# Smaller early chunks, fewer gathers ahead of the first x1, and a later split of the edges, in a CIN layer on 8 cores

## What was changed

The ten chunks have 16, 16, four times 24 and four times 32 rows, where there were nine of 16, 24, 24 and six times 32. GpSimd issues eight gathers (six of chunk 0 and two of chunk 1) and then waits for chunk 0's x1 sum; before, it issued fourteen, the last five of them each behind a wait for a shifted group of fields. The gathers left over follow in the slots of the first tiles. The first split chunk is chunk 4 instead of 2. TensorE turns chunk 0's x0 after its contractions, and ScalarE copies it after the relu. The slots of the next chunk's work and the load of the last layers' weights move.

```diff
-WHOLE = 2
+WHOLE = 4
...
-CHUNK_ROWS = [2 * TR] + [3 * TR] * 2 + [4 * TR] * 6
+CHUNK_ROWS = [2 * TR] * 2 + [3 * TR] * 4 + [4 * TR] * 4
...
-FIRST_PACE = (5, 5, 5, 4, 4, 4, 4, 4, 4, 4)
+AT_ONCE = 2
+FIRST_PACE = (7, 5, 5, 5, 4, 4, 4, 4, 4)
 PACE = 3
 POOL_AT = (0, 2, 4, 6)
 
-MLP_AFTER = 4
+MLP_AFTER = 5
 
 def gathered_by(t):
 
-    return min(GATHER0[NQ], GATHER0[2] + sum(FIRST_PACE[:t]) + PACE * max(0, t - len(FIRST_PACE)))
+    return min(GATHER0[NQ], GATHER0[1] + AT_ONCE + sum(FIRST_PACE[:t]) + PACE * max(0, t - len(FIRST_PACE)))
...
-LATE = {0: 10, 1: 10, 2: 6}
+LATE = {0: 13, 1: 12, 2: 10, 3: 8, 4: 2}
...
-            free = GATHERS[1] - GROUPS
-            gather(0, GATHER0[1] + free)
-            for g in range(GROUPS):
-
-                pool.wait_ge(picked, g + 1)
-                gather(GATHER0[1] + free + g, GATHER0[1] + free + g + 1)
+            gather(0, gathered_by(0))
             pool.wait_ge(x1_sum, 1)
...
             for g in range(KEPT):
                 keep_tile(g)
-            keep_x0(0)
             for i in range(EARLY_PIECES, NEXT_PIECES):
                 high_w2(i)
             relu_x1(0)
+            keep_x0(0)
             for i in range(NEXT_PIECES, PIECES):
                 high_w2(i)
...
-            turn_x0(0)
             pe.wait_ge(w1_sum, 1)
             for e in range(KT):
                 contract(0, e)
+            turn_x0(0)
             for t in range(NT):
```

## What the kernel has to compute

```python
e = jnp.stack([tbl_f[ids[:, f]] for f in range(39)], axis=1)      # 2048 x 39 x 16
def _cin_layer(x0, xk, W, b):
    out = jnp.einsum('bhd,bmd,shm->bsd', xk, x0, W) + b[None, :, None]
    return jax.nn.relu(out)
x1 = _cin_layer(e, e, W1, b1)          # S1 = 128
x2 = _cin_layer(e, x1, W2, b2)         # S2 = 128
z = concatenate([x1.sum(-1), x2.sum(-1)], -1)
h = relu(concatenate([z, dense_ctx], 1) @ W_top1 + b_top1)
h = relu(h @ W_top2 + b_top2)
y = h @ W_top3
```

## Baseline

| what | before |
|---|---|
| time, median of 3 runs | 335.74 us (332.5 to 359.62) |
| time of the profiled execution | 332.94 us |
| its span, slowest core (core 4) | 331.1 us |
| spans of cores 0 to 7 | 326.7, 329.2, 330.0, 326.2, 331.1, 329.7, 328.8, 329.7 us |
| TensorE busy | 311.8 us (94%) |
| VectorE / ScalarE / GpSimd busy | 266.1 / 257.7 / 223.1 us |
| TensorE busy in 0 to 12.7 us | 11.17 us |
| TensorE busy in 12.7 to 23.6 us | 7.36 of 10.9 us |
| TensorE busy in 35 to 66 us | 25.2 of 31 us |
| TensorE busy in 90 to 270 us | 176.9 of 180 us |
| contractions (line 771) | 98 matmul records, 45.0 us busy |
| gathers (line 412) | 88, 1046 ns each |

### One profiled run, no edit

How to read it: one execution, slowest core, us unless ns; L and a number is a source line. 1 busy time by engine, 2 the same in 40 slices (tenths; PEclk the granted TensorE clock), 3 DMA queues, 4 the chain that set the end, 5 groups by cost and what they waited for, 6 DMA issues and landing times.

```text
span 331.1 us, 5041 instructions; the slowest of 8 cores (326.2 to 331.1 us)
## 1 busy us (share of the span) xinstructions
PE 311.8 (94%) x1336; PEld 233.6 (71%) x1336; DVE 266.1 (80%) x647; ACT 257.7 (78%) x927; POOL 223.1 (67%) x220
## 2 busy tenths in 40 slices
PE   8959699699999999999999999999999999999976
PEld 3637467578676777776777677777777777887855
DVE  3439977997996897789888898789978987868881
ACT  1329569569888988898889987998889888948841
POOL 6765749877988898997998789855445554413540
PEclk9998999989999999999999999999999999999997
DMA  7714140025006505101500150024000000000000
GB/s 200 234 15 113 29 112 24 6 47 135 5 19 151 190 5 136 47 3 37 146 3 4 26 158 3 3 59 121 0 2 0 2 0 2 0 2 1 1 0 0
DMA packets 12032, 16.86 MB, mean 51 GB/s; under 512 B 2875, under 2 KB 7258, under 8 KB 11876
## 3 DMA queue, kind: packets, MB, share of 16 engines
q1 hardware_dynamic: 9188, 15.88, 16.7%
q0 software_dynamic: 2816, 0.67, 2.6%
HBM read 15.30 MB, written 1.23 MB: 50 GB/s over the span
## 4 chain that ended last, share of the span: by engine, by line
PE 60%; ACT 19%; DVE 14%; issue 5%; another core or an unknown queue 1%; POOL 0%; DVEq 0%; POOLq 0%
PE ps L869 15%; PE ps L873 13%; PE ps L870 13%; ACT ps L559 9%; ACT lanes L559 7%; PE ps L771 7%; DVE lanes L684 5%; PE ps L834 3%; DVE pair L591 3%; DVE lanes L679 3%; DVE pair_low L598 2%; PE ps L816 1%; ACT x1h L491 1%; PE ps L847 1%
## 5 line engine op out<-in xcount | busy, mean ns | idle before, releaser
L559 ACT ACTIVATE ps<-ps,x 128x128 f32<-128x128 f32 x484 | 134.2, 401 | 19.0 <-PE ps L873 17.4
L869 PE MATMUL ps<-w2h,x1h 128*128 128x512 f32 (+1 forms) x320 | 143.2, 448 | 4.1 <-DVE lanes L679 1.7
L873 PE MATMUL ps<-w2h,x1l 128*128 128x512 f32 (+1 forms) x320 | 125.0, 391 | 0.4 <-DVE x1l L622 0.4
L684 DVE SCALAR_TENSOR_TENSOR lanes<-ps,x,lanes 128x128 f32<-128x128 f32 x412 | 115.2, 341 | 12.5 <-PE ps L873 8.3
L870 PE MATMUL ps<-w2l,x1h 128*128 128x512 f32 (+1 forms) x320 | 124.8, 390 | 0.0
L559 ACT ACTIVATE lanes<-ps,x 128x128 f32<-128x128 f32 x352 | 102.7, 426 | 15.0 <-PE ps L873 14.0
L412 POOL DMA_INDIRECT emb<-table,rows x88 | 92.1, 1046 | 26.7 <-issue 14.3
L679 DVE TENSOR_TENSOR lanes<-ps,lanes 128x512 f32<-128x512 f32 x121 | 82.0, 683 | 21.0 <-ACT ps L559 19.5
L442 POOL TENSOR_TENSOR lanes<-lanes 128x512 f32<-128x512 f32 (+2 forms) x93 | 85.8, 923 | 9.4 <-DVE lanes L679 2.5
L432 POOL TENSOR_TENSOR lanes<-lanes 128x512 f32<-128x512 f32 x32 | 44.2, 1382 | 57.6 <-DVE lanes L679 40.5
L869 PEld LDWEIGHTS ps<-w2h,x1h 128*128 128x128 f32 x320 | 60.8, 190 | 29.1 <-issue 10.5
(11 more groups left out here) (54 smaller groups left out, 128.0 us busy)
## 6 DMA issues: line engine op xcount, KB each, us to landing
fac<-fields SPq DMA_DIRECT2D x30, 234.0 KB
fac<-fields SPq DMA_DIRECT2D x10, 175.5 KB
w2x<-w SPq DMA_DIRECT2D x3, 512.0 KB
mlps<-mlp SPq DMA_DIRECT2D x1, 1410.0 KB, 9.1
emb<-table,rows POOLq DMA_INDIRECT x88
fields<-emb SPq DMA_DIRECT2D x18, 53.6 KB
w2x<-w SPq DMA_DIRECT2D x1, 580.5 KB
x0f<-fields SPq DMA_DIRECT2D x6, 78.0 KB
```

Of the source, the lines that this page charges most:

```text
L559: scale = act.activation(to[:, at], bank[:, at], ACT.Copy, scale=x0[:, t, m:m + 1])
L684: fma = dve.scalar_tensor_tensor(out=to[:, at], in0=bank_at(t, n)[:, at], scalar=x0[:, t, m:m + 1], in1=to[:, at], op0=ALU.mult, op1=ALU.add)
L869: pe.matmul(dst, hi, w2h[:, w], start=True, stop=False)
L873: pe.matmul(dst, lo, w2h[:, w], start=False, stop=True).then_inc(bank_full, 1)
```

## Measured

The kernel now needs 2.8% more time.

The changed kernel takes 341.7 us (341.33 to 342.06, four runs). The kernel before takes 334.12 us as the median of four runs (332.48, 332.5, 335.74 and 359.62). In single runs, 359.62 us for one, the cores of one half of the chip were slowed at a lower clock whatever the kernel; medians hold such runs, ratios leave them out, and where too few others were left no interval is given. The ratio is 1.0277 (341.7 to 332.5 us), with an interval of 1.0252 to 1.0302: the changed kernel is slower, by 2.8%, where 329.5 us had been forecast.

A forecast was written before the change was run, and what follows sets the result against it. TensorE was taken to bound the kernel, busy 311.8 of 331.1 us. The terms -3 - 2.8 + 0.4 + 1 gave -4.4 us on the profiled execution, slightly more on the median; predicted 329.5 us, 325 to 334 eight times in ten.

The forecast's parts named there:

- The step on chunks 1 and 2: In chunks 1 and 2, smaller chunk 1 and chunks 2 and 3 unsplit halve TensorE's waits for split halves and products: 2.8 us.
- The term for the fixed cost of one more chunk: On VectorE and ScalarE, one more chunk has a fixed cost, of which 1 us was put on the path.
- The step on the start: At chunk 0's start, removing five waiting gathers and turning x0 later brings slow cores within about 1 us of core 0: 3 us.
- The step on the cover: Chunk 1's last gather ends near 24.4 us instead of 22.0; multiplies moving three banks, about 2.1 us, just cover it.
- The sum: Over the whole kernel, the terms give -4.4 us on the profiled execution, slightly more on the median; 329.5 us predicted.
- The other side: Cover too thin: chunk 1's factors 3 to 5 us late, repeated at chunks 2 and 3; 342.7 us; slower by over 2%: 0.04.

## Looking back

### Why the prediction was wrong

The forecast was 329.5 us, the time is 341.7. The main cause is the choice of chunks with the slots that go with it: two chunks of two tiles in a row, then four of three tiles. With early gathers, the late split and the late turn of x0 in both, the changed chunks took 341.15 us and those of before 331.1 us, a cost of about 10 us. Stage by stage, over the eight cores, this is 3.3 to 5.6 us in tiles 2 to 4, 4.7 us in tiles 5 to 15 (99.5 against 104.2), and 0.4 us in tiles 16 to 30. The two kernels also differ in how many gathers come early and in when the last layers' weights are loaded; the gathers act on the start of tile 2, and that is 1.2 us earlier with the changed chunks (47.3 against 48.5 us on the slowest cores), so it is not they that cost the time. The load was not tested alone.

**The step on chunks 1 and 2: a smaller chunk 1 and two chunks without the split take away half of TensorE's waits for split halves and for products of the factors, 2.8 us.** This is the step that failed, and with the wrong sign. It joined two things. The lost split was right and too small: alone, with x0 turned later, it made the kernel 1.2% faster (331.1 us), tiles 2 to 4 went to 28.0 us on all cores, and putting the split back into the changed kernel took it to 344.62 us. The smaller chunk 1 was wrong. A chunk is also the time in which the next one is prepared. With chunk 1 of two tiles and its successor of 24 rows, all seven multiplies and contractions are placed in the last eight banks of tile 3, where a chunk of three tiles gives them twenty banks. Tile 3 took 16.2 to 18.4 us, against 10.2 us for the same tile with only the split and the turn changed. A part of that is only moved, as tile 4 took 7.7 us instead of 10.2; the three tiles together took 31.3 to 33.6 us instead of 28.0. With ten banks instead of eight for this work tile 3 took 13.4 to 16.4 us; whether a still earlier slot would save the second short chunk was not run. In the timeline of core 3 of the changed kernel:

```profile
59.45 4.65 DVE L587 TENSOR_TENSOR pair<-fac 117x384 f32<-117x384 f32 x3
59.78 1.27 POOL L433 TENSOR_TENSOR lanes<-lanes 128x512 f32<-128x512 f32 x1
61.24 1.13 POOL L413 DMA_INDIRECT emb<-table,rows  x1 [0.18 <-POOL lanes L433]
61.63 1.62 PE L767 MATMUL ps<-pair,w1c 117*128 117x384 f32 x2 [2.90 <-DVE pair L587]
62.40 1.27 POOL L443 TENSOR_TENSOR lanes<-lanes 128x512 f32<-128x512 f32 x1
...
68.67 0.55 DVE L587 TENSOR_TENSOR pair<-fac 117x384 f32<-117x384 f32 x1
```

Three multiplies took 4.65 us (2.04, 0.55 and 2.22), the first and the third of them beside GpSimd's additions, where one of the same size took 0.55 us later on. TensorE waited 2.90 us for them. The clock, in tile 3 of cores 0 and 3 of the changed kernel (columns as in the windows of the result):

```profile
54.68:70.84 16.16, 12.80 (x49) 8.42 (x50) 13.94 (x28) 8.90 (x34) 12.78 (x13) 1.00 0.17 36
55.70:74.11 18.41, 15.50 (x50) 10.34 (x50) 13.83 (x28) 8.96 (x34) 12.99 (x13) 0.81 0.26 64
```

So the placement itself took the tile to 16.2 us, at a granted clock of 1.00, and the fall of the clock behind the wait added up to 2.2 us: 17.2 us at 0.90 on core 5, 18.4 us at 0.81 on the other six. That two-input VectorE work and GpSimd's reads exclude each other is what the Trainium skill states in SBUF — State Buffer, section "Who interferes with whom". The profiled execution of the changed kernel agrees on all eight cores: the 85 multiplies of 384 columns that overlap none of GpSimd's additions took 0.54 to 0.55 us each, the 139 that overlap one took 0.54 to 2.24 us, 1.06 in the mean. How much of tile 3's length this makes was not tested, as no kernel here was run without GpSimd's additions.

**The term for the fixed cost of one more chunk, 1 us on the path.** Mis-sized. Ten chunks with one short and no shift took 337.91 us, nine took 331.1. It is not the number of VectorE's instructions: fourteen more of them, in chunks of four tiles, cost 0.65 us for each seven. Most of it is placement: with the next chunk's work 6 banks later in three more of its chunks, the same kernel took 333.86 us. The 2.8 us that are left to 331.1 lie mostly in tiles 16 to 30 (134.6 against 132.0 us) and are open. In the changed kernel tiles 5 to 15 are 4.5 us longer on the slowest core. Of these 2.1 us are more work of TensorE: 104 rows instead of 96 are prepared there, 24 of them without the split. At 0.86 and 0.65 us for a whole edge at 32 and 24 rows, and 0.23 and 0.18 us for each of the three split products, I estimate 1.9 us for it. The other 2.5 us are idle time. The chunk of tiles 13 to 15, which prepares the first one of 32 rows, had no shift; with one of 6 banks those tiles went from 30.3 to 28.9 us and the time from 341.7 to 340.08 us. So 1.4 us is placement there, and about 1 us of the idle time is open.

**The step on the start: the slow cores come to within 1 us of the early ones, 3 us off the slowest.** The mechanism was right and the worth wrong. All eight cores began tile 0 at 19.8 to 20.1 us, where three had begun at 23.6 to 26.0. But a core that starts late waits less for chunk 1: before, two of these three had a tile 1 of 13.2 us, while core 2, which started at 20.5, had one of 18.8. So the start of tile 2 on the last core was 48.3 us before and 48.4 after. The premise that the spans differ as the starts do was read from two cores; core 2 with its early start had a span of 330.0 us, the second longest. GpSimd's waits on TensorE do not make the late starts: with twelve unguarded gathers two cores began at 25.9 us.

**The step on the cover: the multiplies move by three banks, 2.1 us, which covers the later gathers.** The move was right and the delay wrong. On core 0 VectorE was ready for the factors 2.2 us later, at 32.83 us. The last gather, though, was to end at 24.4 us instead of 22.0, four gathers at 1.30 us behind the x1 sum. They ran 2.1 us apart and ended at 27.05 us (26.8 on core 3), two of them having taken 1.8 us instead of 1.0. The chunk went out at 29.4 us instead of 23.55, and VectorE waited 5.33 us for its factors instead of 1.03. The cover was for 2.4 us, and the chunk was 5.9 us later. With the gathers issued at once tile 1 fell from 18.0 to 19.5 us to 12.2 us. On the last core to reach tile 2 the late gathers cost 1.1 us in the end (48.4 against 47.3 us), because the early ones cost nearly as much in the start: 341.7 us with late gathers, 341.15 with early ones. Alone in the kernel before they cost 1.0% (338.39 us).

**The sum.** Its terms give -4.4 us, which is 328.5 us on the profiled execution (332.94) and 331.3 on the median then known (335.74); the 329.5 us follow from neither. The end of the kernel, 1.2 us longer on the slowest core, had no term. It went with the clock: 20.4 to 20.9 us on all cores before, at a granted clock of 0.91 to 0.92 in that stretch, and 21.7 to 21.9 us on six cores after, at 0.84. Two cores of a kernel with the chunks of before had the same 21.8 and 21.9 us at 0.84, so it is not shown to be a cost of the change.

**The other side.** The forecast's own rival named the thin cover, with the shortage repeated at chunks 2 and 3, and 342.7 us. Its first half happened; its number was close by luck. With the thin cover taken away by early gathers the time was still 341.15 us, and the waits in tile 3 were no lateness of data: on core 3 no wait for the factors' transfer stands before VectorE's multiplies there. They were seven multiplies in too few banks.

### What to carry to other kernels

Where one chunk is prepared during the one before it, a shorter chunk shortens the time to prepare the next as well; count the banks or slots that are left for that work, and put the small chunk only where the one after it is no longer or where enough banks are left. When chunk sizes change, the slots of the interleaved work have to be found anew (tiles 8 to 10 of the kernel with ten chunks and one short took 28.7 to 28.8 us, and 26.6 to 27.2 with the work 6 banks later), since one instruction ahead of the wrong bank stalls TensorE, and its clock can fall behind the stall (in tile 3 on seven of eight cores). And a gain at the start counts only if the next thing waited for comes earlier too: compare the time of the next meeting point on the last core, not of the first product on one.

### What the runs showed of the hardware

ScalarE and VectorE took up TensorE's finished products late on some cores while GpSimd issued gathers or just after, mostly by 1 to 2.6 us at a time and up to 6 us in all: with twelve unguarded early gathers ScalarE was idle for 1.85 us before a copy and VectorE for 1.87 us before a multiply though TensorE's products were over. In the profiled executions, with fourteen early gathers (five kernels) one to three of eight cores with such gaps began tile 0 at 23 us or later, with twelve (two kernels) two of eight, and with nine or eight (four kernels) none. Three cores were late for another reason, at 23.1 us (nine gathers), 23.5 (eight) and 26.7 (twelve): TensorE waited 2.28, 2.17 and 3.95 us for gathered rows, and its 30 shifting products then took 4.92, 4.62 and 6.18 us instead of 3.28. Which core is hit changed from run to run, and why it comes is open.

In the changed kernel a VectorE multiply of two operands in SBUF took 0.54 to 0.55 us at 384 columns whenever none of GpSimd's additions overlapped it (85 of them, 70 beside a gather), and up to 2.24 us when one did.
